# Routed experts: one scatter a step, prefix sums a step later, loads and stores grouped, TensorE's tile step in reverse order

## The edit

Routing in A: the prefix sums and the row numbers of a group of four batches move one step on (lag 6 for lag 5), so that TensorE sums choices that VectorE finished in the step before. GpSimd scatters one batch in every step, nine steps after its start, and does it after the power of the query norms and ahead of the root, and no longer at the head of the step. B: TensorE does the four parts of its step in the reverse order, oldest tile first; the orders of ScalarE and VectorE stay. SyncE reads four row numbers at a time, and stores two tiles at a time. The answers lie in two DRAM tensors, one for each half of the batches, and C gathers the first half once that half is stored.

```diff
 a_tensor:
+                if b6 is not None and it.m(6, GB) == 3:
+                    e.wait_ge(S("a_qTe"), it.upto(2))
...
+                    e.wait_ge(S("r_M"), count(b6))
+                    e.wait_ge(S("r_Ms"), count(b6))
+                    e.matmul(R[1][:, 1, 160:192], upper[:], r_["M"][:].rearrange("p a b -> p (a b)"), start=True, stop=False)
...
-                    if it.m(5, 4) == 3:
-                        e.wait_ge(S("r_M"), count(b5))
...
 a_vector:
-                    if m == 3:
-                        chosen(b5)
-                        places(b5, it.part, it.m(8, 8) // GB)
+                b6 = it.b(6)
+                if b6 is not None and it.m(6, GB) == 3:
+                    places(b6, half_of(it, 6), it.m(9, 8) // GB)
+                if b5 is not None and m == 3:
+                    chosen(b5)
 a_pool:
-                if it.phase % 4 > 0:
-                    scatter(e, it, it.phase % 4 - 1, 9)
-                if it.phase % 4 == 3:
-                    scatter(e, it, 3, 8)
                 b = it.b(0)
                 if b is not None:
                     split_context(e, a, it, b)
...
                     e.tensor_tensor(a["rq"][:, it.m(1, 2), :], a["vvq"][:], nhalf[:, 0:16], ALU.pow).then_inc(S("a_rq"), 1)
+                scatter(e, it)
                 b = it.b(4)
                 if b is not None:
                     e.wait_ge(S("ac_ve"), count(b))
 b_tensor, the new order of one step:
+                b = it.b(3)
+                    e.wait_ge(S("b_gT"), count(b))
+                    for c in range(2):
+                        mm = e.matmul(bank(6 + q)[:, 0:128], t["gT"][:, q, c, :], w2e[:, bass.ds(2 * k + c, 1), :].rearrange("p a b -> p (a b)"),
+                                      start=(c == 0), stop=(c == 1))
+                    mm.then_inc(S("b_Y"), 1)
+                b = it.b(2)
+                    e.wait_ge(S("b_g"), count(b))
+                    for c in range(2):
+                        mm = e.transpose(bank(4 + q)[:, 128 * c:128 * c + 128], t["g"][:, q, 128 * c:128 * c + 128], ident[:])
+                    mm.then_inc(S("b_T2"), 1)
                 b = it.b(1)
                     e.wait_ge(S("b_xl"), count(b))
                     passes(e, bank(2 + q), [x[:, q, :] for x in t["xT"]],
                            [w[:, bass.ds(k, 1), :].rearrange("p a b -> p (a b)") for w in w13]).then_inc(S("b_H"), 1)
+                b = it.b(0)
+                    e.wait_ge(S(f"b_x{m}"), 4 * (b - m) + 16)
+                    e.transpose(bank(m % 2)[:, 0:128], t["x"][:, m, :], ident[:]).then_inc(S("b_T1"), 1)
 b_sync:
-                    k = e.value_load(table["read"][0:1, bass.ds(b, 1)], min_val=0, max_val=NE * ROOM)
+                    if m == 0:
+                        e.load(read_at, table["read"][0:1, bass.ds(b, 4)])
+                    k = e.snap(read_at[m], min_val=0, max_val=NE * ROOM)
...
-                if b is not None:
+                if b is not None and it.m(8, 2) == 1:
...
-                    e.dma_start(ys[bass.ds(b * 128, 128), :], t["y"][:, m, :]).then_inc(S(f"b_out{m}"), 16)
+                    e.dma_start(ys[h][bass.ds((b - 1 - NT * h) * 128, 256), :].rearrange("(k p) d -> p k d", p=128),
+                                t["y"][:, m - 1:m + 1, :]).then_inc(S(f"b_out{m // 2}"), 16)
 c_pool:
-            for m in range(4):
-                e.wait_ge(S(f"b_out{m}"), 16 * SEG * NT // 4)
+            for m in range(2):
+                e.wait_ge(S(f"b_out{m}"), 16 * NT // 4)
...
-            pipeline(e, NB, 8, 4, body)
+            pipeline(e, NB, 8, 4, body, [NBS], second_half)
```

More of the change, by code:

```diff
@@ L310, in program @@
         xs = [nc.dram_tensor(f"routed{h}", (ZROWS, D), F32, kind="Internal").ap() for h in range(SEG)]
-        ys = nc.dram_tensor("answers", (SEG * YROWS, D), F32, kind="Internal").ap()
+        ys = [nc.dram_tensor(f"answers{h}", (YROWS, D), F32, kind="Internal").ap() for h in range(SEG)]
         made = {}
@@ L508, in body @@
                         .then_inc(S("a_pj"), 1)
-                b5 = it.b(5)
+                b5, b6 = it.b(5), it.b(6)
+                if b6 is not None and it.m(6, GB) == 3:
+                    e.wait_ge(S("a_qTe"), it.upto(2))
+                    if it.static:
+                        e.wait_ge(S("ac_oTe"), it.upto(4))
+                    e.wait_ge(S("r_v"), count(b6, 4, 4))
+                    e.wait_ge(S("r_M"), count(b6))
+                    e.wait_ge(S("r_Ms"), count(b6))
+                    e.matmul(R[1][:, 1, 160:192], upper[:], r_["M"][:].rearrange("p a b -> p (a b)"), start=True, stop=False)
+                    for j in range(GB):
+                        for k in range(j):
+                            e.matmul(R[1][:, 1, 160 + NE * j:168 + NE * j], onesb[:], r_["M"][:, k, :], start=False, stop=False)
+                        mm = e.matmul(R[1][:, 1, 160 + NE * j:168 + NE * j], onesb[:], r_["Ms"][:, half_of(it, 6), :],
+                                      start=False, stop=(j == GB - 1))
+                    mm.then_inc(S("r_pf"), 4)
                 if b5 is not None:
@@ L552, in body @@
                         e.wait_ge(S("r_v"), count(b5, 4, 4))
-                        if it.m(5, 4) == 3:
-                            e.wait_ge(S("r_ps"), count(b5))
+                    if b6 is not None and it.m(6, GB) == 3:
+                        e.wait_ge(S("r_ps"), count(b6))
                     if it.seen(1):
@@ L762, in answers @@
                 e.wait_ge(S("r_w"), 4 * h + 3)
-                e.scalar_tensor_tensor(out=flat2(r_["pos"]), in0=w["sh"][:], scalar=float(h * YROWS), in1=flat2(r_["pr"]),
+                e.scalar_tensor_tensor(out=flat2(r_["pos"]), in0=w["sh"][:], scalar=0.0, in1=flat2(r_["pr"]),
                                        op0=ALU.add, op1=ALU.add).then_inc(S("r_w"), 1)
@@ L891, in root, with half_of, scatter @@
                                    nhalf[:, 0:1], ALU.pow)
-        def scatter(e, it, j, lag):
-            b = it.b(lag)
+        def half_of(it, lag):
+            if it.static:
+                return (it.i - lag) // NBS
+            return (A_PART + it.phase - lag) // NBS if it.part else 0
+        def scatter(e, it):
+            b = it.b(9)
             if b is not None:
+                j = it.m(9, GB)
                 e.wait_ge(S("r_at"), b + (GB - j))
@@ L898, in scatter @@
                 for k in range(2):
-                    e.indirect_dma_start(xs[it.part][:, :], bass.IndirectOffsetOnAxis(ap=r_["ps"][:, it.m(lag, 8) // GB, j, k:k + 1], axis=0),
-                                         r_["xn"][:, it.m(lag, 8), :], None).then_inc(S(f"r_sc{it.m(lag, 8)}"), 16)
+                    e.indirect_dma_start(xs[half_of(it, 9)][:, :],
+                                         bass.IndirectOffsetOnAxis(ap=r_["ps"][:, it.m(9, 8) // GB, j, k:k + 1], axis=0),
+                                         r_["xn"][:, it.m(9, 8), :], None).then_inc(S(f"r_sc{it.m(9, 8)}"), 16)
         def a_pool(e):
@@ L949, in cleared @@
                     e.wait_ge(S("cleared1"), 16)
-            pipeline(e, NB, 8, 8, body, [A_PART], cleared)
+            pipeline(e, NB, 16, 8, body, [A_PART], cleared)
         def split_context(e, t, it, b):
@@ L977, in body @@
             def body(it):
-                b = it.b(0)
+                b = it.b(3)
                 if b is not None:
-                    m = it.m(0, 4)
+                    q = it.m(3, 2)
+                    k = e.snap(expert_of[it.m(3, 8)], min_val=0, max_val=NE - 1)
                     if past(b - 2):
-                        e.wait_ge(S("b_xl"), count(b - 2))
-                    e.wait_ge(S(f"b_x{m}"), 4 * (b - m) + 16)
-                    e.transpose(bank(m % 2)[:, 0:128], t["x"][:, m, :], ident[:]).then_inc(S("b_T1"), 1)
+                        e.wait_ge(S("b_ye"), count(b - 2))
+                    e.wait_ge(S("b_gT"), count(b))
[4 more added lines that the diff above has]
+                b = it.b(2)
+                if b is not None:
+                    q = it.m(2, 2)
+                    if past(b - 2):
+                        e.wait_ge(S("b_gT"), count(b - 2))
+                    e.wait_ge(S("b_g"), count(b))
+                    for c in range(2):
+                        mm = e.transpose(bank(4 + q)[:, 128 * c:128 * c + 128], t["g"][:, q, 128 * c:128 * c + 128], ident[:])
+                    mm.then_inc(S("b_T2"), 1)
                 b = it.b(1)
@@ L995, in body @@
                            [w[:, bass.ds(k, 1), :].rearrange("p a b -> p (a b)") for w in w13]).then_inc(S("b_H"), 1)
-                b = it.b(2)
+                b = it.b(0)
                 if b is not None:
-                    q = it.m(2, 2)
+                    m = it.m(0, 4)
                     if past(b - 2):
[L1000 to L1005, removed]
-                if b is not None:
[L1007 to L1015, removed]
+                        e.wait_ge(S("b_xl"), count(b - 2))
+                    e.wait_ge(S(f"b_x{m}"), 4 * (b - m) + 16)
```

(32 more changed lines are left out.)

## The program it belongs to

```
x = x + attention_0(ctx, layernorm(x))            # 16 query heads, 4 key heads, 77 keys
h = layernorm(x)                                  # 4096 tokens x 128
p = softmax(h @ wg.T);  w, idx = top_k(p, 2);  w = w / sum(w)
y_e = (silu(h @ w1[e].T) * (h @ w3[e].T)) @ w2[e].T      # e = 0..7, inner width 256
x = x + sum over the two chosen e of w_e * y_e
x = x + attention_1(layernorm(x), ctx)            # 16 heads of 8
x = x + two layers of local attention and a gated feed-forward
```

## The kernel as it stood

| what | value |
|---|---|
| median of three runs | 1816.65 us (1814.92 to 1817.01) |
| profiled execution: time, span | 1819.09 us, 1817.3 us |
| PE, PEld, DVE, ACT, POOL busy | 86%, 70%, 69%, 61%, 49% of the span |
| chain that ended last, by engine | PE 31%, DVE 29%, ACT 18%, issue 10%, POOL 6% |
| loads of a tile in B (`b_x<-routed`) | x80, 64 KB, 1.8 us from issue to landing |
| stores of a tile in B (`answers<-b_y`) | x80, 64 KB, 1.6 us from issue to landing |

### One profiled run, no edit

The page is one execution under the profiler, slowest core; times in us unless marked ns, Lnnn a source line. Parts: engine busy times, 40 slices in busy tenths (PEclk is TensorE's granted clock), DMA queues, the critical chain, the costliest instruction groups (busy, mean ns, idle before and its releaser), DMA issues.

```text
span 1817.3 us, 39452 instructions
## 1 busy us (share of the span) xinstructions
PE 1554.5 (86%) x12442; PEld 1279.5 (70%) x12443; DVE 1259.1 (69%) x3068; ACT 1112.2 (61%) x2628; POOL 884.2 (49%) x785
## 2 busy tenths in 40 slices
PE   4888898888858995989887799999868899999868
PEld 3777777777747774767665588888746688888746
DVE  6877777776745445777776588888655577777556
ACT  4876776676624443766665477777622577777522
POOL 4666766665631003444441577777500677777400
PEclk8989998898879997999999899999989899999879
DMA  9600000000002223000000000000000000000000
GB/s 385 243 4 10 13 6 9 12 14 6 10 18 67 67 69 94 17 18 14 14 16 3 11 15 14 14 14 14 10 3 4 9 16 14 14 14 14 9 14 35
DMA packets 76185, 61.22 MB, mean 34 GB/s; under 512 B 40896, under 2 KB 61760, under 8 KB 75328
## 3 DMA queue, kind: packets, MB, share of 16 engines
q1 hardware_dynamic: 72000, 51.70, 8.8%
q0 software_dynamic: 4096, 8.40, 1.6%
HBM read 21.30 MB, written 30.41 MB: 28 GB/s over the span
## 4 chain that ended last, share of the span: by engine, by line
PE 31%; DVE 29%; ACT 18%; issue 10%; POOL 6%; SPq 2%; DMA 2%; DVEq 0%; POOLq 0%; ACTq 0%
ACT d_p L657 9%; DVE slot L1561 4%; DVE d_ss L1544 4%; PE slot L595 4%; DVE d_B L1552 4%; DVE d_A L1550 4%; ACT d_sq L1484 3%; PE slot L1137 3%; PE slot L438 3%; PE slot L1672 2%; PE slot L1188 2%; PE slot L439 2%; PE slot L440 2%; ACT c_pT L1214 2%; PE slot L1183 2%
## 5 line engine op out<-in xcount | busy, mean ns | idle before, releaser
L1599 POOL TENSOR_TENSOR d_r<-d_vv,nhalf 128x16 f32<-128x16 f32 x64 | 186.1, 2907 | 251.3 <-DVE d_vv L1549 251.3
L657 ACT ACTIVATE d_p<-slot,d_nm,d_r 128x128 f32<-128x128 f32 x512 | 185.5, 468 | 48.4 <-DVE d_nm L1565 48.4
L890 POOL TENSOR_TENSOR rs<-mv,nhalf 128x1 f32 (+1 forms) x160 | 97.2, 607 | 239.2 <-DVE mv L885 225.2
L657 ACT ACTIVATE a_p<-slot,a_nm,a_rq 128x77 f32<-128x77 f32 x512 | 163.9, 429 | 43.1 <-DVE a_nm L681 43.0
L1544 DVE TENSOR_REDUCE d_ss<-d_sq 128x16 f32<-128x1024 f32 x64 | 78.1, 1220 | 106.4 <-ACT d_sq L1484 106.4
L1601 POOL TENSOR_TENSOR d_A<-d_A,d_B 128x1024 f32<-128x1024 f32 x64 | 151.2, 2362 | 0.0
L1469 PE MATMUL slot<-d_v,d_pT 128*128 128x65 f32 x1024 | 122.3, 273 | 0.0
L1469 PEld LDWEIGHTS slot<-d_v,d_pT 128*128 128x128 f32 x1024 | 120.6, 193 | 0.0
L657 ACT ACTIVATE c_p<-slot,c_nm 128x77 f32<-128x77 f32 x512 | 116.8, 360 | 4.4 <-DVE c_nm L1248 4.4
L1214 ACT ACTIVATE c_pT<-slot 77x1024 f32<-77x1024 f32 x64 | 65.5, 1023 | 74.9 <-PE slot L1137 74.7
L595 PE MATMUL slot<-wo,a_oT 128*128 128x128 f32 x512 | 93.5, 359 | 0.0
(11 more groups left out here) (282 smaller groups left out, 4656.4 us busy)
## 6 DMA issues: line engine op xcount, KB each, us to landing
routed<-zero SPq DMA_DIRECT2D x2, 9216.0 KB, 49.4
b_x<-routed SPq DMA_DIRECT2D x80, 64.0 KB, 1.8
answers<-b_y SPq DMA_DIRECT2D x80, 64.0 KB, 1.6
X<-in_x SPq DMA_DIRECT2D x2, 1024.0 KB, 7.3
d_zx<-Z SPq DMA_DIRECT2D x64, 32.0 KB
H<-Z SPq DMA_DIRECT2D x64, 32.0 KB
out<-f_o SPq DMA_DIRECT2D x8, 256.0 KB, 2.0
d_zx<-Z SPq DMA_DIRECT2D x64, 31.8 KB
```

The source lines that it names most:

```text
L657: i = e.activation(t["p"][:, h, :], R[slot][:, k // nbank, nk * (k % nbank):nk * (k % nbank) + nk], ACT.Exp, bias=t["nm"][:, h:h + 1], sca ...
L890: return e.tensor_tensor(rs[:, bass.ds(b, 1)], mv[:, bass.ds(b, 1), 1:2].rearrange("p a b -> p (a b)"), nhalf[:, 0:1], ALU.pow)
L1599: e.tensor_tensor(t["r"][:, p, :], t["vv"][:, p, :], nhalf[:, 0:16], ALU.pow).then_inc(S("d_key"), 1)
```

## Timing with the edit

The kernel now needs 5.0% more time.

The change makes the kernel slower: 1908.34 us (median of 8 runs, 1906.37 to 1916.86) for 1817.62 us of the kernel before in the same runs, a ratio of 1.0503 with a 95% interval of 1.0484 to 1.0522. The forecast had been 1849 us, with 1812 to 1888 us as its range.

What follows compares the result with a forecast made beforehand. The prediction took stage B to set the outcome, through TensorE's new order against ScalarE's unchanged one. From 1816.65 us it added 76 for B and took off 40 for A and 4 for C: about 1849 us, range 1812 to 1888 us.

Steps and rivals of the forecast that it cites:

- A's term: Stage A: one scatter a step and prefix sums not awaited, four steps 54.5 us for 61.1, 40 us gained in six groups.
- B's mechanism: Stage B: TensorE's step opens on the copy of i-2, queued on ScalarE behind the copy of i and the SiLU.
- B's term: Stage B: about 2.75 us a step, some 82 steps taking 225 us, 76 us more than before.
- round trip: Stage B, each step: transpose to copy 0.31 us, copy 0.28, SiLU 0.38, last copy 0.38; 1.35 us, less some overlap.
- C's 4 us: Stage C: starts on gathered rows, an estimated gain of 4 us.
- The relief of SyncE: Stage B: reading by fours and storing by pairs would give back up to 0.4 us a tile.

## Review

### Why the prediction was right in direction and too small in size

Stage A is the first attention with the routing, B the experts, C the second attention, which gathers the experts' answers. Of the 59 us between the forecast of 1849 us and the measured 1908.34 us, A's term makes 37, B's 16.5 and C's 3.5; the rest lies between the profiled executions, which the stages are read from, and the medians.

**The main cause of the slowdown is TensorE's reversed order in stage B.** Put alone into the kernel before, it took B from 150.6 to 243.0 us, as much as the full change (243.1). With the old order put back in the changed kernel B took 134.6 us and the whole 0.9904 of the time before (interval 0.9885 to 0.9923). So the other parts of the change, together, are a gain of about 1%.

**B's mechanism was forecast, and a second round stands behind it.** The prediction said that TensorE's step now opens on a copy which ScalarE queues behind the copy of a newer tile and the SiLU, and that the newer copy needs TensorE's last instruction of the step. The trace shows that: TensorE's last product waited 1.12 us in each of 80 tiles for this copy, 89.7 us in all, against 92.5 us of loss in B. But this round of 2.86 us, the longer one, hides a second, which was not forecast. With the orders of ScalarE and VectorE reversed as well B still took 202.3 us, because the reversed order also puts the second transposes of a tile ahead of the first products of the next: a round of 2.35 us through SiLU and product, where a step in the old order takes 1.47 us when nothing waits. The old order gives every result almost a whole step of TensorE's work to come back; the reversed one leaves it only the parts that stand between.

**B's term was too small: 76 us forecast, 92.5 us measured.** The forecast took 2.75 us a step: a round trip of 1.35 us through ScalarE and 1.47 us of TensorE's work, less 0.07 us for overlap. Measured are 1.40 and 1.46 us, 2.86 us, with nothing left to overlap. That the round trip came out so near is in part luck: the forecast added three whole durations on ScalarE, 1.04 us, where the copies and the SiLU start 0.18 and 0.26 us behind one another and the matmul 0.65 us behind the last copy's start, 1.09 us in all. Every fourth step takes about 0.5 us more, most of it where TensorE reads the expert numbers; the forecast had no term for that. The mean is 2.97 us, and 0.22 us more in each of some 82 steps is 18 us. The granted clock stayed at 0.98, so the gaps cost nothing there.

The Trainium skill, "TensorE: Matmul & The Clock Gate", Part 1, says that TensorE's clock has a full rate and half of it, and that activity releases the throttle. The trace of B agrees only so far that gaps of 1.12 us a step did not bring the lower rate (the granted clock was 1.00 from 560 us to 785 us).

**A's gain was the step that failed: 40 us forecast, 2.7 us measured, and that within the spread between profiles.** The prediction read 13.13 us from a step of the kernel before in which one batch is scattered, and took it for every step of the change. But there GpSimd scattered right behind the root of the layernorm (at the head of its next step), and VectorE, which needs only the root, worked on meanwhile. The change put the scatter ahead of the root, and VectorE's next layernorm waits for that root. VectorE's row and then GpSimd's next power, which needs VectorE in turn, in the trace before and in the trace after, one step each:

```profile
250.32 0.35 DVE L667 TENSOR_SCALAR r_xn<-X,mv,rs 128x128 f32<-128x128 f32 x1 [0.80 <-POOL rs L890]
...
254.79 1.05 POOL L922 TENSOR_TENSOR a_rk<-a_vvk,nhalf 77x4 f32<-77x4 f32 x1 [0.73 <-DVE a_vvk L812]
```
```profile
216.29 0.35 DVE L670 TENSOR_SCALAR r_xn<-X,mv,rs 128x128 f32<-128x128 f32 x1 [2.83 <-POOL rs L895]
...
220.34 1.02 POOL L931 TENSOR_TENSOR a_rk<-a_vvk,nhalf 77x4 f32<-77x4 f32 x1 [2.93 <-DVE a_vvk L817]
```

VectorE stands idle for 2.83 us where it stood for 0.80, and then GpSimd stands idle for 2.93 us where it stood for 0.73. A step is now a closed round: 4.82 us from the root to GpSimd's next power (215.52 to 220.34), 7.36 us from there to the end of the power for the query norms (227.70), and 2.54 us of scatter up to the next root, 14.72 us, the shortest of the four steps. The four even steps then take as long as the two long and two short ones did, 61.68 for 61.11 us. With the scatter moved behind the root, and nothing else changed, A ended 25.4 us earlier, so about that much of the 40 us was there to be had; the rest was too hopeful, since the step with the row numbers still took 15.82 us there, for 12.90 us of an undisturbed one.

The Trainium skill, "GPSIMD Engine Reference", Key points, names GpSimd as the only engine for indirect DMAs. No run here tries another.

**C's 4 us did not come: 0.5 us measured for C and D together, within the spread between profiles.** The prediction named no row for the 4 us. GpSimd could gather once half the answers were stored, and did so from 679.33 us on, while B ran to 788.5 us. But in its order the root of the first batch stands behind the second gather, and that needs VectorE's mix, which comes after B. GpSimd's rows after:

```profile
679.33 1.00 POOL L1358 DMA_INDIRECT c_yg<-answers,c_gi  x1 [0.88 <-POOL c_gi L1354]
...
683.88 0.95 POOL L1358 DMA_INDIRECT c_yg<-answers,c_gi  x1 [0.31 <-issue]
799.44 1.92 POOL L895 TENSOR_TENSOR rs<-mv,nhalf 128x1 f32<-128x1 f32 x1 [114.61 <-DVE mv L1291]
```

Two batches were gathered ahead, and then GpSimd stood for 114.61 us. The early gather took nothing off the chain, since VectorE, ahead of its first mix, splits the weights of C, and waits for their load, before (first block) as after:

```profile
699.38 4.95 DMA stage<-in_wqkv
...
709.52 1.93 POOL rs L890
```
```profile
789.28 4.96 DMA stage<-in_wqkv
...
799.44 1.93 POOL rs L895
```

The root comes 10.8 us after VectorE's last copy of an answer before and 10.9 us after it with the change.

**The relief of SyncE was real, and hidden.** The prediction said that reads by fours and stores by pairs could give up to 0.4 us a tile, the rest between 1.87 us and the shortest step of 1.47 us, and put it down mostly to the tile loads; the rows that it names show no load and nothing of SyncE. With TensorE's old order B got 16 us shorter in 80 tiles, 0.2 us a tile, half of that rest; under the reversed order they gave nothing, 243.1 us in B with them and 243.0 without. The old order of TensorE together with the scatter behind the root was not tried.

### What to carry to other kernels

In a software pipeline over in-order engines, write down for each result how much work its engine's order leaves between the instruction that sends it out and the one that takes it back, and check it against the orders of the other engines: in this kernel newest part first on every engine leaves nearly a step, and oldest first only what stands between. An instruction that nobody waits for belongs behind the short one for which another engine waits, not ahead of it. When several changes go in together, time the order of each engine by itself: here, in one stage, one part cost 92 us and the rest, once that part was taken back, gained 16.

### What was not expected of the hardware

A copy on ScalarE was followed by TensorE's matmul 0.65 us after the copy's start, though the copy shows 0.39 us: 0.26 us pass from its end to the start of the matmul on its data. The scatter of one batch takes GpSimd 2.5 us, two issues of 1.09 and 0.96 us with gaps of 0.17 and 0.30 us. And TensorE at 61% busy in B (147.56 of 243.10 us), with a gap in every step, kept a granted clock of 0.98 (1.00 once the first 15 us were over), while in A with the scatter moved behind the root it fell to 0.53 for 3.3 us late in a step in which TensorE had been 73% busy (6.96 us in the 9.56 us before).
